# Bias products issued ahead of their operand's wait, and a new order of steps on four engines, in a fused two-layer gated cross-attention kernel

## The chip, the cores and the metric

One core of one Trainium2 chip runs the whole program in one launch. The metric is device microseconds (us) of one execution, lower is better. The profile's span (first to last instruction) is 2.4 us shorter than the same execution's time.

## The reference, cut to what is computed

1024 tokens (2 batches of 512) of width 128, 32 context rows for each batch, 16 heads of 8. Everything is float32.

```python
def reference(x, ctx, mask, g_xattn, g_ffn, ...):
    x = x + tanh(g_xattn[0]) * L0_xattn(layernorm(x), ctx)        # A: cross attention, softmax over 32 keys
    x = x + tanh(g_ffn[0])   * L0_ffn(layernorm(x))               # B
    x = x + tanh(g_xattn[1]) * L1_xattn(layernorm(x), ctx, mask)  # C: cross attention, masked
    x = x + tanh(g_ffn[1])   * L1_ffn(layernorm(x))               # D
    return x

def L0_ffn(x):                                   # B
    h = rmsnorm(x, gamma1)
    q = h @ Wq + bq;  k, v = split((h @ Wdown + bdown) @ Wup + bup)
    out = softmax(q k^T / sqrt(8), over the 16 heads of one token) v
    x = x + (out @ Wo + bo)
    h2 = rmsnorm(x, gamma2);  gate = softmax(h2 @ Wg + bg)         # 8 experts
    return x + sum_e gate[e] * (h2 @ We[e])

def L1_ffn(x):                                   # D
    router = softmax(x @ Wr + br)                                  # 64 experts
    fs = grouped_top_k(router)        # sorts each expert's column over all tokens, groups of 64
    h = silu(x @ Wup + bup) * (x @ Wgate + bgate) * fs
    return h @ Wdown + fs @ bdown
```

## The kernel before, in words

The 1024 tokens are 8 tiles of 128, one token on each partition. Up to the sort, every tile goes through the stages A, B, C and the beginning of D (to the router's scores). The sort needs the scores of all tiles, so it starts when the last tile's scores are there. After it come the hidden products, the choice of groups and the down products; the change doesn't touch those.

The part ahead of the sort is cut into steps. A step has two letters and the number of its tile, 0 to 7. Four engines have a part of each step: PE multiplies into one of eight PSUM banks, ACT copies out or takes exponentials, DVE reduces and adds, POOL takes broadcast products. The table `ORDER` lists, for each engine, in which order it issues its parts. An engine works through its row strictly in order, and each part begins with the waits for its inputs (`read_out`, or `wait_ge` on a semaphore) and for its bank (`bank_free`). So a part whose input is late holds all that stands behind it on its engine.

The steps that the prediction speaks of, in the order in which a tile meets them:

- AP: stage A's projection with its bias (`project_o`, PE), added to x on DVE; ACT then takes the scales of the next norm (`scales_b`, L652 to L659).
- BN: POOL normalises the tile (L533). BY: PE transposes it, ACT copies it.
- BK: PE makes q, k, v with their bias (`heads_qkv`, L942), ACT copies them (L701).
- BQ: POOL's product of q and k (L542). BR: DVE reduces it (L1221 and on), ACT takes the exponential (L709).
- BA: POOL's product of these and v (L552). BE and BO: DVE sums and reduces it (L1245, L1250).
- BP: PE projects with a bias (`project_o`), DVE adds (L1262 and on). BH: ACT takes the rms norm (L714 to L721). BT: PE transposes it, ACT copies it (L727).
- BL: the gate's logits with their bias (`gate_logits`). BF and BG: ACT makes four gated copies each (L740), BX and BZ: PE transposes them.
- BM: the experts' 16 matmuls (L971), added on DVE (L1278 and on), and the next norm's rstd on ACT (L644, L646). CN: POOL normalises for stage C (L561).
- CS: PE's scores, and on DVE a mask, a maximum and a subtraction (L1181, L1184, L1187). CP: stage C's projection with its bias. DN: DVE normalises for stage D. DL: the router's logits with their bias (`router`).

A bias is a matmul of its own: `bias(dst, row)` multiplies a one-row selector with the bias row into the bank (`start=True`), and the real product is accumulated on it (`stop=True`). Every float32 matmul shows as two passes. In the kernel before, such a part first waits for everything, the product's operand too, and then issues both:

```python
bank_free(pe, "BL", t)
read_out(pe, "BT", t)
bias(pW[:, 256:256 + E0], brow[:, BG:BG + E0])
mm(pW[:, 256:256 + E0], h2T[:, :], wg[:, :], start=False, stop=True).then_inc(filled["W"], 1)
```

Of the kernel before, what the change touches and what calls it, by code (L numbers as in the profile page):

```python
# [44 lines left out]
def gated_layers(nc, a, out):  # L45
# [24 lines left out]
    with ExitStack() as ctx:  # L70
# [71 lines left out]
        def shared(*dims):  # L142
            n = 1
            for d in dims:
# [185 lines left out]
                CY1 BO5 AP7 CQ1 BP5 BT4 BL4 BM3 CT0 BY7 BT5 CS1 BK7 BL5 CV0 BX4 CY2 CO0 CP0 CQ2 BZ4 BO6 BP6 BM4 BX5 CY3 CS2  # L330
                CT1 CQ3 BT6 BZ5 BL6 CV1 CT2 CO1 BM5 DY0 BX6 CP1 BO7 CV2 DL0 BP7 CO2 BZ6 CY4 CS3 BM6 DY1 CP2 BT7 DL1 CY5 CT3
                BL7 CQ4 CV3 DY2 CS4 CO3 BX7 CY6 CP3 CQ5 BZ7 CQ6 BM7 DY3 CT4 DL2 CS5 CV4 DL3 CY7 CQ7 CS6 CO4 CT5 CS7 CV5 CP4
                CT6 CO5 CV6 CT7 CP5 CO6 DY4 CV7 CP6 DL4 CO7 CP7 DY5 DY6 DL5 DL6 DY7 DL7
            """,
            "scalar": """
                AY0 XR0 AQ0 SU0 AY1 AQ1 AS0 SU2 AT0 AY2 AS1 AQ2 SU4 AT1 AO0 AY3 AS2 AP0 AT2 AQ3 AO1 BY0 AP1 AS3 BK0 AY4 AO2
                AT3 BY1 SU1 AP2 BK1 AQ4 AO3 BY2 BR0 BK2 AP3 AY5 AS4 AQ5 AT4 BR1 AY6 AO4 AQ6 AS5 BY3 BK3 BO0 AT5 AP4 AY7 AQ7
                BR2 BH0 BY4 BT0 BO1 BL0 AO5 BF0 AS6 BH1 BK4 BG0 BT1 BX0 AP5 BZ0 BR3 BL1 BF1 AS7 BO2 AT6 BY5 BM0 BG1 BX1 BK5
                BR4 BZ1 BH2 AT7 BT2 BO3 BL2 BF2 BG2 BX2 BR5 AO6 BH3 BM1 AP6 BT3 CY0 BZ2 CQ0 BO4 BL3 BF3 BG3 BY6 BX3 BK6 CS0
                AO7 BM2 CY1 BO5 BH4 AP7 BT4 BZ3 BH5 CQ1 BR6 BL4 BY7 BT5 BM3 CT0 BF4 BK7 BL5 CS1 CO0 CY2 BG4 BX4 BF5 BO6 BZ4  # L340
                BG5 CQ2 CP0 BX5 CY3 BR7 BH6 CT1 BT6 CS2 BM4 BZ5 BL6 CQ3 BF6 CO1 CT2 BG6 DY0 BM5 BO7 BX6 CP1 DL0 CO2 BZ6 BH7
                CY4 DY1 CS3 BT7 BM6 CY5 CP2 CT3 BL7 CQ4 BF7 DY2 BG7 CO3 CY6 BX7 CS4 CQ5 BZ7 CP3 CQ6 DL1 DY3 CT4 BM7 DL2 CY7
                CS5 CQ7 DL3 CO4 CT5 CS6 CT6 CS7 CO5 CP4 CT7 CO6 DY4 CP5 CO7 CP6 DL4 DY5 DY6 CP7 DL5 DL6 DY7 DL7
# [1153 lines left out]
```

## Time and profile before

| what | us |
|---|---|
| median of the 2 runs (lowest, highest) | 317.07 (316.28, 317.86) |
| the profiled execution's own time | 314.96 |
| its span | 312.6 |
| busy: PE, DVE, ACT, POOL | 252.7, 233.0, 134.3, 107.7 |
| first hidden product on PE (end of the part ahead of the sort) | 179.5 |

The profile is of one execution, taken by the hardware. Times in its rows count from the first instruction. Idle time of an engine stands in brackets at the instruction that ended it, with what it had waited for. "issue" there means that nothing in the profile shows a wait. The granted clock is TensorE's, as a share of 2.4 GHz.

### The profile page before, as it was taken

What the parts mean: (1) busy time and instruction counts of PE and PEld (TensorE: products, weight loads), DVE (VectorE), ACT (ScalarE), POOL (GpSimd) and SP (SyncE); (2) the same over time, 40 slices, a digit from 0 to 9 for tenths busy, and PEclk for the clock granted to TensorE, in tenths of its full rate; (3) what the DMA queues carried; (4) which work ended last, traced back from release to release, by engine and by line L of the source; (5) the groups of instructions that cost most, each with busy time, mean ns of one, the idle gap of its engine ahead of it and who ended that gap; (6) DMA issues with size and microseconds to landing.
All of it is one profiled execution on the core that took longest, in us unless ns stands there. A gap on an engine that the chain in (4) does not pass through costs nothing.

```text
span 312.6 us, 4198 instructions
## 1 busy us (share of the span) xinstructions
PE 252.7 (81%) x1266; PEld 181.5 (58%) x1266; DVE 233.0 (75%) x547; ACT 134.3 (43%) x419; POOL 107.7 (34%) x83
## 2 busy tenths in 40 slices
...
DMA packets 12375, 5.92 MB, mean 19 GB/s; under 512 B 3099, under 2 KB 11842, under 8 KB 12354
## 3 DMA queue, kind: packets, MB, share of 16 engines
...
q8 instruction: 10, 0.16, 0.2%
...
q10 hardware_dynamic: 580, 0.00, 0.1%
...
## 4 chain that ended last, share of the span: by engine, by line
PE 52%; DVE 23%; POOL 10%; issue 8%; ACT 4%; DMA 1%; SPq 0%; DVEq 0%; ACTq 0%; POOLq 0%
PE pE L1083 10%; PE pS L1008 9%; PE pE L1008 8%; POOL products L542 6%; PE pO L971 4%; PE pS L884 3%; POOL products L552 3%; PE pO L906 2%; DVE mx L1184 2%; DVE pS L1181 2%; PE pS L1066 2%; PE pS L798 2%; DVE pE L1221 1%; DVE gsb L1391 1%; PE pW L798 1%
## 5 line engine op out<-in xcount | busy, mean ns | idle before, releaser
L542 POOL TENSOR_TENSOR products<-hg_low 128x2048 f32<-128x2048 f32 x8 | 36.0, 4501 | 9.7 <-ACT hg_low L701 9.7
L552 POOL TENSOR_TENSOR products<-eB,hg_low 128x2048 f32<-128x2048 f32 x8 | 35.9, 4492 | 6.8 <-ACT eB L709 6.8
L785 ACT ACTIVATE silu<-pS,bug 128x512 f32<-128x512 f32 x32 | 21.9, 687 | 32.0 <-PE pS L1008 31.9
L1008 PE MATMUL pS<-yTD,w_up_gate 128*128 128x512 f32 x64 | 34.0, 613 | 1.2 <-issue 1.2
L1008 PE MATMUL pE<-yTD,w_up_gate 128*128 128x512 f32 x64 | 33.7, 609 | 0.9 <-DVE hg_low L1345 0.9
L587 POOL TENSOR_TENSOR fs<-gt,rT 128x512 f32<-128x512 f32 x1 | 1.3, 1279 | 82.2 <-DVE fsr L1443 82.2
L971 PE MATMUL pO<-we,gsb 128*128 128x128 f32 x128 | 21.9, 343 | 1.7 <-DVE o L1204 0.9
L971 PEld LDWEIGHTS pO<-we,gsb 128*128 128x128 f32 x128 | 20.9, 254 | 3.9 <-issue 2.8
L884 PE MATMUL pS<-hg_low,qT 128*128 128x512 f32 x32 | 21.2, 750 | 2.0 <-ACT qT L677 1.9
L1008 PEld LDWEIGHTS pS<-yTD,w_up_gate 128*128 128x128 f32 x64 | 12.6, 198 | 16.7 <-issue 16.2
L1008 PEld LDWEIGHTS pE<-yTD,w_up_gate 128*128 128x128 f32 x64 | 12.2, 194 | 16.4 <-issue 13.3
L1336 DVE TENSOR_TENSOR sorts<-sorts 128x256 f32<-128x256 f32 x47 | 20.6, 438 | 0.5
L798 PE MATMUL pW<-brow,row 128*128 128x128 f32 (+1 forms) x68 | 16.5, 328 | 5.4 <-ACT h2T L727 3.5
L740 ACT ACTIVATE allgs<-h,gex 128x128 f32<-128x128 f32 x64 | 20.1, 392 | 0.1
L1221 DVE TENSOR_REDUCE pE<-products 128x256 f32<-128x2048 f32 x8 | 18.3, 2289 | 2.0 <-POOL products L542 1.9
L1337 DVE TENSOR_TENSOR sorts<-sorts 128x256 f32<-128x256 f32 x47 | 19.6, 417 | 0.0
L1083 PEld LDWEIGHTS pE<-wdn,hg_low 128*128 128x128 f32 x128 | 18.5, 209 | 0.7
L1245 DVE TENSOR_REDUCE pE<-products 128x128 f32<-128x2048 f32 x8 | 18.2, 2276 | 0.6 <-POOL products L552 0.6
L1083 PE MATMUL pE<-wdn,hg_low 128*128 128x128 f32 x128 | 18.6, 293 | 0.0
L798 PEld LDWEIGHTS pW<-brow,row 128*128 128x128 f32 x68 | 12.6, 229 | 9.1 <-issue 5.1
L1083 PE MATMUL pE<-wdn,hg_high 128*128 128x128 f32 x128 | 17.4, 275 | 0.0
L1083 PEld LDWEIGHTS pE<-wdn,hg_high 128*128 128x128 f32 x128 | 16.7, 192 | 0.4
...
## 6 DMA issues: line engine op xcount, KB each, us to landing
...
```

Of the source, the lines that this page charges most:

```text
L542: nc.gpsimd.tensor_tensor(prod[:, t % 2, :].rearrange("p (h g d) -> p h g d", h=H, g=H), q.unsqueeze(2).to_broadcast([P, H, H, HD]), k.uns ...
L552: nc.gpsimd.tensor_tensor(prov[:, t % 2, :].rearrange("p (h d g) -> p h d g", h=H, d=HD), w.unsqueeze(2).to_broadcast([P, H, HD, H]), v.un ...
L740: ins = nc.scalar.activation(hgate[:, k, :], h2[:, t % 2, :], ACT.Copy, scale=gex[:, t % 2, k:k + 1])
L785: nc.scalar.activation(silu[:, u % 4, :], pS[b][:, :], ACT.Silu, bias=bug[:, 0, c:c + 1]).then_inc(silu_done, 1)
L798: mm(dst, row0[:, :], row, start=True, stop=False)
L884: mm(score_bank[place[s + "S", t]][:, :], qT[:, l, t % 2, :], kblk[l][:, b, :, :].rearrange("p h k -> p (h k)")).then_inc(filled[place[s + ...
L971: m = mm(pO[:, P:2 * P], hgateT[:, k * P:(k + 1) * P], we[:, k, :], start=k == 0, stop=k == E0 - 1)
L1008: return mm(dst, weights, yTD[:, b * HALF:(b + 1) * HALF])
L1083: m = mm(pE[b][:, tokens], hidden_values(c, b)[:, tokens], wdn[:, c, :], start=c == 0 and j == 0, stop=c == NC - 1 and j == TB - 1)
L1221: v.tensor_reduce(score_ps, prod[:, t % 2, :].rearrange("p (s d) -> p s d", d=HD), AX.X, ALU.add).then_inc(redqk, 1)
L1336: steps.mark(v.tensor_tensor(dlo, lo, hi_back, ALU.max))
L1337: steps.mark(v.tensor_tensor(dhi, hi, lo_back, ALU.min))
```

## The change

Four PE parts (AP, BP and CP in `project_o`, BK, BL, DL) now wait for their bank, issue the bias, and only then wait for the product's operand. Before tile 0's parts, the waits for the loaded bias rows stand ahead of the bias. The number of matmuls is the same. `ORDER` has new rows for all four engines.

```diff
@@ ORDER, the second line of "tensor"; all four rows are new
-                AP1 AS3 BK0 AO2 AY4 AT3 BY1 AP2 SU1 BK1 AV3 AQ4 AO3 AS4 BY2 AP3 BK2 AY5 AQ5 AT4 AS5 AV4 AY6 AO4 AQ6 AP4 BY3
+                AT2 BK0 AY4 AV2 BY1 AO2 AQ4 AP2 AS4 BK1 AT3 BY2 AY5 AV3 AQ5 SU1 AT4 AS5 AY6 AO3 AP3 AQ6 BK2 AV4 AT5 AS6 AO4
@@ project_o
                 bank_free(pe, step + "P", t)
-                read_out(pe, step + "O", t)
-                if (stage, t) == (1, 0):
-                    pe.wait_ge(ld_rows[2], 16 * 5)
+                if t == 0:
+                    pe.wait_ge(ld_rows[min(stage, 1) * 2], (32, 16 * 5, 16 * 5)[stage])
                 at = (BO0, BOF, BO1)[stage]
                 w = (wT[0][:, 3, :], fo[:, :], wT[1][:, 3, :])[stage]
                 bias(pW[:, 0:D], brow[:, at:at + D])
+                read_out(pe, step + "O", t)
                 mm(pW[:, 0:D], oT[:, stage, t % 2, :], w, start=False, stop=True).then_inc(filled["W"], 1)
@@ heads_qkv
                 bank = score_bank[place["BK", t]]
+                bank_free(pe, "BK", t)
                 if t == 0:
-                    for k in (4, 5):
-                        read_out(pe, "SU", k)
+                    read_out(pe, "SU", 5)
+                    pe.wait_ge(ld_rows[2], 16 * 5)
+                bias(bank[:, 0:3 * D], brow[:, BQKV:BQKV + 3 * D])
+                if t == 0:
+                    read_out(pe, "SU", 4)
                     pe.wait_ge(scaled0, 3)
-                    pe.wait_ge(ld_rows[2], 16 * 5)
-                bank_free(pe, "BK", t)
                 read_out(pe, "BY", t)
-                bias(bank[:, 0:3 * D], brow[:, BQKV:BQKV + 3 * D])
                 mm(bank[:, 0:3 * D], yT[:, 1, t % 2, :], wqkv[:, :], start=False, stop=True).then_inc(filled[place["BK", t]], 1)
@@ gate_logits; router is changed in the same way
                 bank_free(pe, "BL", t)
+                bias(pW[:, 256:256 + E0], brow[:, BG:BG + E0])
                 read_out(pe, "BT", t)
-                bias(pW[:, 256:256 + E0], brow[:, BG:BG + E0])
                 mm(pW[:, 256:256 + E0], h2T[:, :], wg[:, :], start=False, stop=True).then_inc(filled["W"], 1)
```

Line numbers of the changed kernel are one higher from `heads_qkv`'s product on (L942 becomes L943).

Three places show what the new rows move. On PE, in the words of the table, the part around BK6 read `CQ0 BO4 CS0 BM2 BY6 BX3 BK6` and now reads `CS0 BL3 BZ2 AV7 BY6 BO4 BK6 BP4 AO7 BX3 BM2`; and `BY7 BT5 CS1 BK7` became `BY7 BM3 CY2 CS1 BT5 CV0 BL5 BX4 BK7`.

POOL before, from BQ5 to BQ6: L542 is a BQ, L552 a BA, L561 a CN, L533 a BN.

```order
L542 TENSOR_TENSOR products<-hg_low 128x2048
L552 TENSOR_TENSOR products<-eB,hg_low 128x2048
L561 TENSOR_SCALAR yC<-x_tok,mv,rstd 128x128
L552 TENSOR_TENSOR products<-eB,hg_low 128x2048
L533 TENSOR_SCALAR hg_low<-x_tok,mv,ustd 128x128
L561 TENSOR_SCALAR yC<-x_tok,mv,rstd 128x128
L542 TENSOR_TENSOR products<-hg_low 128x2048
```

POOL after the change, from CN0 to BQ6:

```order
L561 TENSOR_SCALAR yC<-x_tok,mv,rstd 128x128
L542 TENSOR_TENSOR products<-hg_low 128x2048
L552 TENSOR_TENSOR products<-eB,hg_low 128x2048
L533 TENSOR_SCALAR hg_low<-x_tok,mv,ustd 128x128
L552 TENSOR_TENSOR products<-eB,hg_low 128x2048
L561 TENSOR_SCALAR yC<-x_tok,mv,rstd 128x128
L542 TENSOR_TENSOR products<-hg_low 128x2048
```

CN0 now stands ahead of BQ5, and BN6 ahead of BA5.

ACT before, from CY3 (L671) to BT6 (L727): the exponential BR7 (L709) stands ahead of tile 6's norm BH6 (L714 to L721).

```order
L671 ACTIVATE yT<-pTA 128x128
L709 ACTIVATE eB<-sB 128x256
L714 ACTIVATE sq,ssq<-xp 128x128
L716 ACTIVATE lns<-ssq,eps 128x1
L718 ACTIVATE rms<-lns 128x1
L721 ACTIVATE h<-xp,rms 128x128
L689 ACTIVATE silu<-pE 128x512
L727 ACTIVATE h2T<-pTB 128x128
```

ACT after the change, from BH6 to BR7:

```order
L714 ACTIVATE sq,ssq<-xp 128x128
L716 ACTIVATE lns<-ssq,eps 128x1
L718 ACTIVATE rms<-lns 128x1
L721 ACTIVATE h<-xp,rms 128x128
L644 ACTIVATE lnv<-mv,eps 128x1
L646 ACTIVATE rstd<-lnv 128x1
L727 ACTIVATE h2T<-pTB 128x128
L709 ACTIVATE eB<-sB 128x256
```

BR7 now stands behind BH6, BM4 (L644, L646) and BT6.

DVE before, from BO7 (L1245, L1250): BM5 (L1278 to L1150) and CP1 (L1212) follow it; CS3 stands 18 rows behind BO7's first.

```order
L1245 TENSOR_REDUCE pE<-products 128x128
L1250 TENSOR_TENSOR o<-pE,rec 128x128
L1278 RECIPROCAL grec<-gsum 128x1
L1282 SCALAR_TENSOR_TENSOR x_tok<-pO,grec,x_tok 128x128
L1146 BN_STATS st<-x_tok 128x6
L1150 BN_AGGR mv<-st 128x2
L1212 SCALAR_TENSOR_TENSOR x_tok<-pW,tg,x_tok 128x128
```

DVE after the change, from CS3 (L1182 to L1188) to BO7 (L1246, L1251), with DN0, BM5 and BE7 between:

```order
L1182 COPY_PREDICATED pS<-maskt,neg 128x512
L1185 TENSOR_REDUCE mx<-pS 128x16
L1188 TENSOR_TENSOR silu<-pS,mx 128x512
L1160 TENSOR_SCALAR yD<-x_tok,mv,rstd 128x128
L1279 RECIPROCAL grec<-gsum 128x1
L1283 SCALAR_TENSOR_TENSOR x_tok<-pO,grec,x_tok 128x128
L1147 BN_STATS st<-x_tok 128x6
L1151 BN_AGGR mv<-st 128x2
L1236 TENSOR_REDUCE den<-eB 128x16
L1240 RECIPROCAL rec<-den 128x16
L1246 TENSOR_REDUCE pE<-products 128x128
L1251 TENSOR_TENSOR o<-pE,rec 128x128
```

CS3 and BM5 now stand ahead of BO7.

## Rows read from the trace of the kernel before

**Rows 1.** Busy time by stage: window, its length, each engine's busy us (x), granted clock.

```profile
35.00:130.00 95.00, 74.09 (x394) 56.45 (x392) 79.65 (x161) 63.75 (x229) 80.08 (x27) 0.86 0.02 5
130.00:180.00 50.00, 42.31 (x240) 35.84 (x240) 33.03 (x97) 27.76 (x99) 8.92 (x6) 0.77 0.00 1
```

**Rows 2.** Waits up to 180 us: waiter <- awaited: total us, times, longest.

```profile
POOL yC L561 <- ACT rstd L646: 22.8, 3, 11.5
...
POOL products L542 <- ACT hg_low L701: 9.7, 2, 7.8
...
POOL products L552 <- ACT eB L709: 6.8, 3, 4.0
```

**Rows 3.** Timeline of POOL, 88 to 129 us: start, us, instruction, idle before.

```profile
88.75 4.49 POOL L552 TENSOR_TENSOR products<-eB,hg_low 128x2048 f32<-128x2048 f32 x1 [0.58 <-ACT eB L709]
93.22 0.79 POOL L533 TENSOR_SCALAR hg_low<-x_tok,mv,ustd 128x128 f32<-128x128 f32 x1
...
102.56 4.50 POOL L542 TENSOR_TENSOR products<-hg_low 128x2048 f32<-128x2048 f32 x1 [7.78 <-ACT hg_low L701]
...
110.84 4.50 POOL L552 TENSOR_TENSOR products<-eB,hg_low 128x2048 f32<-128x2048 f32 x1 [2.22 <-ACT eB L709]
115.29 4.53 POOL L542 TENSOR_TENSOR products<-hg_low 128x2048 f32<-128x2048 f32 x1
...
124.61 4.48 POOL L552 TENSOR_TENSOR products<-eB,hg_low 128x2048 f32<-128x2048 f32 x1 [4.01 <-ACT eB L709]
```

**Rows 4.** Timeline of PE, 96 to 102 us: BM2, BY6, and BK6's product.

```profile
96.77 3.09 PE L971 MATMUL pO<-we,gsb 128*128 128x128 f32 x16
99.70 0.27 PE L863 MATMUL pTA<-ident,hg_low 128*128 128x128 f32 x1
...
101.15 0.81 PE L942 MATMUL pS<-wqkv,yT 128*128 128x384 f32 x2
```

**Rows 5.** Timeline of ACT, 91 to 128 us: part of AP6, BR7, BT6, BM4.

```profile
91.86 0.19 ACT L655 ACTIVATE ustd<-lnu 128x1 f32<-128x1 f32 x1
...
124.11 0.42 ACT L709 ACTIVATE eB<-sB 128x256 f32<-128x256 f32 x1
...
126.23 0.28 ACT L727 ACTIVATE h2T<-pTB 128x128 f32<-128x128 f32 x1
...
127.77 0.29 ACT L644 ACTIVATE lnv<-mv,eps 128x1 f32<-128x1 f32 x1 [0.47 <-DVE mv L1150]
```

**Rows 6.** Timeline of DVE, 129 to 140 us: BO7, BM5, CS3.

```profile
129.65 2.28 DVE L1245 TENSOR_REDUCE pE<-products 128x128 f32<-128x2048 f32 x1
...
133.57 0.35 DVE L1282 SCALAR_TENSOR_TENSOR x_tok<-pO,grec,x_tok 128x128 f32<-128x128 f32 x1 [1.24 <-PE pO L971]
...
134.28 0.18 DVE L1150 BATCH_NORM_AGGREGATE mv<-st 128x2 f32<-128x6 f32 x1
...
137.97 0.75 DVE L1181 COPY_PREDICATED_SCALAR pS<-maskt,neg 128x512 f32 x1
...
139.49 0.69 DVE L1187 TENSOR_TENSOR silu<-pS,mx 128x512 f32<-128x512 f32 x1
```

**Rows 7.** Timeline of PE and its weight loads, 172 to 180 us: CP7, DL7, first hidden product.

```profile
172.33 0.77 PE L798 MATMUL pW<-brow,row 128*128 128x128 f32 x2 [0.46 <-ACT oT L695]
...
172.68 0.55 PEld L929 LDWEIGHTS pW<-wT,oT 128*128 128x128 f32 x2
...
172.89 0.64 PE L929 MATMUL pW<-wT,oT 128*128 128x128 f32 x2
...
177.28 0.66 PE L798 MATMUL pS<-brow,row 128*128 128x64 f32 x2 [0.80 <-ACT yTD L671]
...
177.73 0.64 PE L982 MATMUL pS<-wr,yTD 128*128 128x64 f32 x2
...
179.52 2.05 PE L1008 MATMUL pS<-yTD,w_up_gate 128*128 128x512 f32 x2 [1.15 <-issue]
```

**Rows 8.** Timeline of PE, BK0's bias, the first of its form.

```profile
31.97 1.49 PE L798 MATMUL pS<-brow,row 128*128 128x384 f32 x2
```

More of the change, by code:

```diff
@@ L330, in gated_layers @@
[L330 to L333, printed above, removed]
+                AY0 SV0 AQ0 SU0 AY1 AS0 AQ1 AY2 AS1 AQ2 AT0 SU2 AS2 AY3 SU5 AV0 AT1 SU4 AQ3 AV1 AO0 AP0 SU3 AS3 AO1 AP1 BY0
@@ L334, in gated_layers @@
+                CS2 CQ3 CV1 CS3 BT6 BZ5 CO1 BL6 BM5 CT2 DY0 BX6 DL0 CP1 CY4 CV2 BZ6 BO7 BP7 CO2 DY1 CT3 CP2 CY5 BM6 CQ4 BT7
+                CV3 DY2 BL7 CS4 DL1 CY6 CO3 BX7 CQ5 CP3 CQ6 CS5 BZ7 CT4 BM7 DY3 DL2 CV4 CS6 CO4 CY7 CT5 CP4 CQ7 CV5 CS7 CO5
+                CT6 DL3 CV6 CP5 CT7 CO6 CV7 CP6 CO7 DY4 CP7 DL4 DY5 DL5 DY6 DY7 DL6 DL7
             """,
             "scalar": """
-                AY0 XR0 AQ0 SU0 AY1 AQ1 AS0 SU2 AT0 AY2 AS1 AQ2 SU4 AT1 AO0 AY3 AS2 AP0 AT2 AQ3 AO1 BY0 AP1 AS3 BK0 AY4 AO2
@@ L337, in gated_layers @@
[L337 to L340, printed above, removed]
@@ L341, in gated_layers @@
[L341 to L343 removed]
+                AY0 AQ0 AY1 XR0 AQ1 SU0 AY2 AS0 AQ2 SU2 AT0 AS1 AY3 AT1 SU4 AO0 AS2 AQ3 AP0 AO1 BY0 AT2 AP1 BK0 AY4 BY1 AO2
+                AQ4 AS3 AP2 BK1 AT3 BY2 AS4 AY5 AQ5 BR0 AT4 SU1 AY6 AO3 AP3 AQ6 BK2 AS5 BR1 AT5 AO4 BO0 BY3 AP4 BH0 BT0 AY7
@@ new lines, in gated_layers @@
+                BL0 BO1 BK3 BG0 BF0 AO5 AQ7 BR2 BH1 BY4 BX0 AS6 BT1 BR3 BK4 AP5 BZ0 BL1 BF1 BO2 BG1 BH2 BM0 BY5 AT6 BT2 AS7
+                BK5 BX1 BL2 BO3 CY0 BZ1 AT7 BR4 AO6 BH3 BG2 CQ0 BF2 BR5 BT3 BX2 BM1 AP6 BZ2 BY6 BL3 BO4 BF3 BK6 BG3 AO7 BH4
+                BX3 CS0 CY1 BZ3 BO5 BT4 CT0 AP7 CQ1 BL4 BY7 BM2 BH5 BR6 BT5 BF4 BG4 BX4 BK7 BZ4 BL5 CO0 BF5 CY2 BM3 CS1 BX5
+                CQ2 BO6 BG5 CY3 CT1 CP0 CQ3 BH6 BM4 BT6 BR7 BZ5 BL6 CO1 CS2 BF6 CT2 BM5 DY0 BG6 CY4 BX6 CS3 BO7 CP1 BZ6 CO2
@@ L348, in gated_layers @@
-                AP6 BO4 BE5 BL3 AV7 BO5 CS0 BM2 BP4 AP7 BP5 BR6 BL4 BM3 BE6 CS1 BL5 CV0 BO6 CP0 BR7 BP6 CS2 BM4 BE7 DN0 BL6
-                CV1 BO7 BM5 CP1 CV2 DL0 BP7 DN1 DW0 CS3 BM6 CP2 DL1 BL7 DN2 CV3 CS4 CP3 DN3 DW1 BM7 DL2 CS5 CV4 DL3 DW2 CS6
-                CS7 CV5 CP4 DW3 CV6 DN4 CP5 CV7 CP6 DL4 DN5 DN6 CP7 DW4 DL5 DN7 DL6 DW5 DW6 DL7 DW7
+                AN0 AN1 AN2 AN3 XS0 SV0 AS0 AS1 XN0 SU5 AV0 AS2 AV1 AP0 SU3 AS3 AP1 AV2 AP2 AS4 BR0 AV3 BE0 AS5 AP3 BR1 AV4
+                BO0 AP4 BE1 BP0 BO1 BL0 AV5 BR2 BP1 AS6 BR3 BE2 AP5 BE3 BL1 BO2 AS7 BP2 BM0 BO3 BL2 BR4 AV6 BP3 BR5 BE4 AP6
```

17 lines of the change are left out of this document (10 added, 7 removed).

## The prediction

> **What bounds the kernel now.** I read the busy time by stage first. From 35 to 130 us, POOL is busy for 80 of 95 us and DVE for 80, PE for 74: three engines in lockstep, none quite full. From 130 to 180 us PE is busy for 42 of 50, DVE for 33, POOL for 9, with a granted clock of 0.77 [rows 1]. The reader is to see that the first stage is set by the alternation of POOL's products with what other engines do between them, and the second by latency: one tile's steps after another, with no engine to blame. Whatever stands after the first hidden product at 179.52 us [rows 7] takes 312.6 - 179.5 = 133.1 us and isn't changed. So the whole answer is how much earlier or later that product starts.
>
> Next I read who waits for whom. POOL's products wait for ACT's copy of q, k, v for 9.7 us in all, 7.8 of it once, and for ACT's exponential for 6.8 us, 4.0 of it once [rows 2]. The timeline of POOL says where: 7.78 us ahead of BQ6, 2.22 ahead of BA6, 4.01 ahead of BA7 [rows 3]. Together with the 0.58 us ahead of BA5 these 14.6 us are all that can be won on POOL, and only if nothing else holds the last tile. BA7 ends at 124.61 + 4.48 = 129.1, and from there to the first hidden product it is 50.4 us of the last tile's chain, with other tiles' steps in between.
>
> **A, tile 7's exponential on ACT.** This is the move that I take to cost most. BR7 began at 124.11, and BA7 waits for it. In the new row it stands behind BH6, BM4 and BT6. In the run of before the copy of BT6 ended at 126.23 + 0.28 = 126.51 [rows 5]. BH6 hangs on tile 6's projection, which DVE adds directly after BR7's reductions in both orders, so BT6 can hardly come sooner. BR7 would then start 126.51 - 124.11 = 2.4 us later, and so would BA7. If BM4's two short rows are late too, it is 127.77 + 0.29 - 124.11 = 3.95 us; DVE's new row has BM4 ahead of BR7, so I take 2.4. It is nothing if BP6 and BH6 come early. **A = +2.4 (0 to +3.95).** The Trainium skill's page "TensorE: Matmul & The Clock Gate" (Architectural detail, engine queue depths) says that ACT and DVE are strictly first in, first out, while PE may pull weight loads forward; by it ready work never passes the waiting norm, and the sum is the one that I use.
>
> **B, POOL's wait ahead of BQ6.** PE did BM2 (3.09 us) ahead of BY6, and BK6 after both [rows 4]; the new row puts BM2 behind BK6. That brings BK6's product from 101.15 + 0.81 = 101.96 to about 98.9, its copy to 99.4, and BQ6 from 102.56 to about that: 3.1 us. On POOL itself BN6 now stands ahead of BA5 and must wait for ustd of AP6, ready at 91.86 + 0.19 = 92.05 [rows 5]. With that BN6 would end at 92.9, BA5 run to 97.4, CN1 to 98.2: BA5 is 4.1 us later than its 88.75 [rows 3], but BQ6's 99.4 still holds. What remains of it at BQ7 is another matter. BK7 now stands behind BX4, whose gated copies on ACT come after BR6's exponential and BT5. So BQ7 follows the exponential by a chain through both engines, where before it followed BA6 without a gap (115.29 after 110.84 + 4.50). I let that chain eat the gain. **B = 0 (-3.1 to 0).** Elsewhere POOL's products only change places with each other (BA1 with BQ2, BA3 with BQ4), each 4.5 us either way. CN0 ahead of BQ5 is a new wait, with BQ5 and all later products behind it; it costs nothing as long as BM0's rstd is ready, and I count it with the rivals. KB0 ahead of SC0 and the later XR0 and XN0 fall into time in which POOL and DVE wait for stage A anyway. SP's transfers stand as they stood, in the same order.
>
> **C, work that is moved ahead of BO7 on DVE.** In the run of before BO7 starts at 129.65, and DVE does BM5 (0.89 us from 133.57 to 134.46) and CS3 (2.21 us, 137.97 to 140.18) behind it, in the middle of tile 7's chain [rows 6]. In the new row both stand ahead of BO7. While BA7 is late by A, DVE has room for them: it was idle for 1.24 us there even so. Tile 7's way to the end then has one CS and one BM less in it: 2.21 + 0.89 = 3.1 us. **C = -3.1 (0 if PE rather than DVE sets that stretch).**
>
> **D, the bias ahead of the wait.** It can only save where PE stood idle until the operand came and the step lies on the last chain. At BP7 and BL7 PE was busy without a gap up to the bias, so there is nothing to hide it in. At CP7 PE had waited 0.46 us for ACT, and the product starts 172.89 - 172.33 = 0.56 us behind the bias; at DL7 it had waited 0.80 us, and the distance is 177.73 - 177.28 = 0.45 us [rows 7]. Here those waits cover the bias whole or nearly so. **D = -1.0.** If BP7 and BL7 come to wait as well, it is -1.5 (half of CP7's 0.56 us each, an estimate for twice the clock). The other end: the product's weight load, which lay under the bias (it starts at 172.68, 0.21 us ahead of its product), is then no longer covered, and 0.2 us of each saving is lost: -0.6. The Trainium skill's same page (Step-by-step: what each phase is for) says that PE loads the next weights while a matmul runs; by that rule the load, here the awaited operand itself, loses its cover, and the sum would end 0.4 us higher.
>
> **E, the start.** BK0's bias took 1.49 us [rows 8] with the first POOL product waiting for it; behind the new order it runs while ACT copies BY0. But a product that starts 1.5 us sooner meets POOL's later waits of 14.6 us, which soak it up. **E = 0 (-1.5 to 0).**
>
> Sum: 2.4 + 0 - 3.1 - 1.0 + 0 = -1.7 us. The profiled execution would come from 314.96 to 313.3; it ran 2.1 us below the median of the runs shown, so for the median I say 317.07 - 1.7 = 315.4 us, about half a per cent.
>
> **The rivals.** *Faster: the late exponential is swallowed.* If BP6 and BH6 come early enough, A is 0; half of B is kept (-1.5), C and the long D hold (-3.1, -1.5), and half of E: -0.8. That is -6.9, 310.2 us. For it speaks that the three waits of POOL are long and each is ended by another engine's place in a row, which is what a row can mend. Against it: both of the last two products hang on parts that were moved back (BK7, BR7).
>
> *Slower: DVE waits for CS3 with BO7 behind it.* CS3 is a new wait ahead of BO7. In the run of before its scores reached DVE only at 137.97. If PE gets to CS3 at a time p, DVE is through CS3 at p + 2.2, through DN0, BM5 and BE7 (about 1.9 us together, an estimate from the 0.89 us of BM5 and two like it) at p + 4.1; BO7 then starts at p + 4.1 instead of 129.65, and with C and D off (-4.1) the end moves by p - 129.65. At the old p that is +8.3 us, 325.4 us. It decides from p = 136 on, where it is +6.3. For it: the granted clock of 0.77 and a PE that was busy for 42 of 50 us. Against it: PE's new row has CS3 well ahead, before BT6 and BZ5, and its inputs (CN3, done by POOL before BA7) are early.
>
> *It does nothing.* The biases fill gaps that tile 7 doesn't feel, and A and C cancel: 317 us.
>
> **How the numbers follow.** The forecast has a chance of 0.50, the faster rival 0.28, the slower one 0.16, no effect 0.06. Two per cent, which is about what a measurement of this kernel can tell from no change, is 6.3 us: 310.7 and 323.4 us. The faster rival lies beyond it, and a little of the forecast: faster 0.30. The slower one and a little more: 0.17. Within 2%: 0.53. The forecast's own bounds: with all low ends -3.1 - 3.1 - 1.5 - 1.5 = -9.2, with all high ends 3.95 - 0.6 = +3.4, so it reaches some 308 to 320.5. The range takes in the faster rival and leaves most of the slower one out: 308 to 322.
>
> **What the profile after would show.** A: ACT's exponential of tile 7 directly behind the copy of h2T, and POOL idle for 5 us or more ahead of the last L552. B: BQ6's idle time gone or below 5 us, that of L552 before it grown. C: CS3's three rows and BM5 on DVE ahead of the last L1246, without idle time before them; idle time there with "PE pS" as its end is the slower rival. D: at CP7 and DL7 the bias starts before ACT's copy ends, and the product right after it. The prediction is wrong where the last L552 starts before 124.6 us, or where the first hidden product starts more than 6 us away from 178.

## The result, and the profile after

The changed kernel takes 293.4 us (median of 11 runs, 292.7 to 298.8) against 316.0 us of the kernel before: a ratio of 0.936, with an interval of 0.932 to 0.941. The forecast was 315.4 us with a range of 308 to 322. The kernel is faster by 6.4%, which is more than any case that I had worked out; it lies beyond even the faster rival's 310.2. Some executions of a kernel run 1.5% or more above its fastest, at a lower granted clock, and the ratios and their intervals leave these out.

The profiled execution of the changed kernel ran 291.7 us, with a span of 289.9 us (312.6 before). First its busy time by stage, in the columns of [rows 1] (behind the length: PE, PE's weight loads, DVE, ACT, POOL, then the granted clock). I cut the stages at events rather than at round times: from POOL's first product BQ0 to the end of its last, BA7; from there to the first hidden product; and the rest.

```profile
29.41:119.96 90.55, 70.56 (x416) 52.40 (x415) 82.45 (x164) 66.18 (x234) 79.50 (x27) 0.94 0.08 17
119.96:157.52 37.56, 31.80 (x220) 25.68 (x221) 30.29 (x97) 25.89 (x93) 9.71 (x8) 1.00 0.00 1
157.52:289.90 132.38, 110.47 (x527) 71.81 (x527) 101.20 (x222) 25.45 (x37) 2.63 (x2) 0.87 0.02 5
```

The kernel before, cut at the same two events:

```profile
35.19:129.08 93.89, 73.21 (x389) 56.00 (x389) 78.76 (x157) 62.84 (x224) 79.30 (x27) 0.85 0.02 4
129.08:179.52 50.44, 42.52 (x244) 35.82 (x243) 33.88 (x101) 28.48 (x102) 9.70 (x8) 0.78 0.00 1
```

So the 22.7 us of span went from four places: 5.8 us ahead of BQ0 (35.2 to 29.4), 3.3 us between BQ0 and the end of BA7, **12.9 us in the last stretch** (50.4 to 37.6, called the tail from here on), and 0.7 us behind it. The tail's granted clock went from 0.78 to 1.00, and PE's busy time in it from 42.5 to 31.8 us. POOL's own busy time is the same to 0.2 us.

The waits of POOL that answer [rows 2] (waiter, awaited: us in total, times, longest; here of the whole program):

```profile
POOL yC L561 <- ACT rstd L646: 20.4, 4, 9.9
...
POOL hg_low L533 <- ACT ustd L655: 8.0, 4, 3.2
POOL products L552 <- ACT eB L709: 7.4, 3, 5.6
```

The wait for the copy of q, k, v (L542) is gone. The timeline of POOL shows it at BQ6, which answers the 102.56 of [rows 3]:

```profile
85.90 4.52 POOL L552 TENSOR_TENSOR products<-eB,hg_low 128x2048 f32<-128x2048 f32 x1
...
91.15 4.53 POOL L542 TENSOR_TENSOR products<-hg_low 128x2048 f32<-128x2048 f32 x1
...
100.12 4.50 POOL L552 TENSOR_TENSOR products<-eB,hg_low 128x2048 f32<-128x2048 f32 x1 [1.48 <-ACT eB L709]
104.58 4.52 POOL L542 TENSOR_TENSOR products<-hg_low 128x2048 f32<-128x2048 f32 x1
...
115.45 4.51 POOL L552 TENSOR_TENSOR products<-eB,hg_low 128x2048 f32<-128x2048 f32 x1 [5.57 <-ACT eB L709]
```

BQ6 at 91.15 follows the work ahead of it without a wait (7.78 us before), BQ7 at 104.58 follows BA6 directly, as before, and of the products' long waits only BA7's grew, from 4.01 to 5.57 us.

### The profile page after: what moved, and what is told of

Same layout as the page of the kernel before. It is cut to its first block, busy times and chain, and to the rows that moved or that the text cites. A ratio compares the mean times of both kernels' runs of the same rounds, so it can differ in the third digit from the quotient of the medians.

```text
span 289.9 us, 4154 instructions
## 1 busy us (share of the span) xinstructions
PE 233.7 (81%) x1266; PEld 164.6 (57%) x1266; DVE 233.4 (81%) x547; ACT 134.5 (46%) x419; POOL 108.0 (37%) x83
## 4 chain that ended last, share of the span: by engine, by line
PE 45%; POOL 23%; DVE 16%; issue 9%; ACT 4%; DMA 1%; SPq 1%; DVEq 0%; POOLq 0%; ACTq 0%
POOL products L542 11%; PE pE L1084 10%; PE pS L1009 9%; POOL products L552 9%; PE pE L1009 9%; PE pO L906 2%; PE pS L1067 2%; POOL hg_low L533 1%; PE pS L884 1%; PE pO L972 1%; DVE gsb L1392 1%; DVE sorts L1337 1%; DMA hg_low<-in_L_xattn_Wo 1%; DVE hg_low L1160 1%; PE pTA L863 1%
## 5 line engine op out<-in xcount | busy, mean ns | idle before, releaser
L552 POOL TENSOR_TENSOR products<-eB,hg_low 128x2048 f32<-128x2048 f32 x8 | 36.0, 4506 | 7.4 <-ACT eB L709 7.4
L542 POOL TENSOR_TENSOR products<-hg_low 128x2048 f32<-128x2048 f32 x8 | 36.1, 4511 | 0.0
L1246 DVE TENSOR_REDUCE pE<-products 128x128 f32<-128x2048 f32 x8 | 18.2, 2270 | 0.8 <-POOL products L552 0.8
L1084 PEld LDWEIGHTS pE<-wdn,hg_low 128*128 128x128 f32 x128 | 17.8, 202 | 0.7
L1084 PE MATMUL pE<-wdn,hg_low 128*128 128x128 f32 x128 | 17.8, 285 | 0.0
L884 PE MATMUL pS<-hg_low,qT 128*128 128x512 f32 x32 | 17.7, 637 | 0.0
L972 PE MATMUL pO<-we,gsb 128*128 128x128 f32 x128 | 15.8, 277 | 1.7 <-ACT gsb L747 1.5
L972 PEld LDWEIGHTS pO<-we,gsb 128*128 128x128 f32 x128 | 14.9, 192 | 2.1 <-issue 2.1
L798 PE MATMUL pW<-brow,row 128*128 128x128 f32 (+1 forms) x68 | 14.0, 287 | 0.5 <-DVE pE L1263 0.5
L561 POOL TENSOR_SCALAR yC<-x_tok,mv,rstd 128x128 f32<-128x128 f32 x8 | 6.4, 803 | 20.4 <-ACT rstd L646 20.4
```

The source lines that it names most:

```text
L542: nc.gpsimd.tensor_tensor(prod[:, t % 2, :].rearrange("p (h g d) -> p h g d", h=H, g=H), q.unsqueeze(2).to_broadcast([P, H, H, HD]), k.uns ...
L552: nc.gpsimd.tensor_tensor(prov[:, t % 2, :].rearrange("p (h d g) -> p h d g", h=H, d=HD), w.unsqueeze(2).to_broadcast([P, H, HD, H]), v.un ...
L884: mm(score_bank[place[s + "S", t]][:, :], qT[:, l, t % 2, :], kblk[l][:, b, :, :].rearrange("p h k -> p (h k)")).then_inc(filled[place[s + ...
L972: m = mm(pO[:, P:2 * P], hgateT[:, k * P:(k + 1) * P], we[:, k, :], start=k == 0, stop=k == E0 - 1)
L1084: m = mm(pE[b][:, tokens], hidden_values(c, b)[:, tokens], wdn[:, c, :], start=c == 0 and j == 0, stop=c == NC - 1 and j == TB - 1)
L1246: v.tensor_reduce(oraw, prov[:, t % 2, :].rearrange("p (s g) -> p s g", g=H), AX.X, ALU.add).then_inc(redav, 1)
```

## The experiments

Times are ratios to the kernel before, with their intervals; one per cent is 3.2 us. Where I give times inside a run, they are of its one profiled execution.

### Which half of the change: the bias, or the order

```diff
 # e1_old_ahead: rows of before, functions of the change (bias ahead of the wait)
 # e2_new_behind: rows of the change, functions of before (bias behind the wait)
```

> The old rows of ORDER, the bias ahead of the operand's wait. Order theory (the new rows remove waits by themselves): 314 to 317 us, ratio to before 0.99 to 1.00, granted clock near before's 0.86. Path theory (each bias leaves the chain of waits): the 9.7 + 3.5 + 2.5 + 1.6 + 1.0 + 0.8 + 0.8 = 19.9 us that PE idled ahead of a bias hides some of the biases, 306 to 311 us, the clock as before. Clock theory (the biases fill PE's waits, TensorE stays at its upper level): 296 to 305 us with a mean granted clock above 0.90.

> The new rows of ORDER, the bias behind the wait as in the kernel before. Order theory: 293 to 298 us, ratio 0.93 to 0.945. Path theory: 303 to 308 us, clock above 0.9. Clock theory: 305 to 316 us, and the granted clock falls back to 0.85 to 0.88.

Measured: e1 0.993 (0.989 to 0.997), e2 0.960 (0.955 to 0.964). The order alone is worth 4.1%, the bias alone 0.7%, both 6.4%: together more than their sum. So the bias ahead of its wait (the hoist, from here on) gains 2 us among the old rows and 7 us among the new ones.

### Is it the bias leaving the path, or PE having more to do

```diff
+            def filler(dst, row):
+                mm(dst, row0[:, :], row, start=True, stop=True)
...
                 bank_free(pe, "BL", t)
+                filler(pW[:, 256:256 + E0], brow[:, BG:BG + E0])
                 read_out(pe, "BT", t)
                 bias(pW[:, 256:256 + E0], brow[:, BG:BG + E0])
```

e3 has this with the rows of before, e4 with the new ones, at the four places of the change: the bias product is issued ahead of the wait and again behind it. The path is as long as without the hoist, but PE has something to do while it waits.

> The old rows; the bias is issued twice, once ahead of the wait as a filler whose sum is overwritten, and once behind the wait as in the kernel before. So the path behind each wait is that of before, and only PE's activity differs: 96 matmul passes or so more. Clock theory: 298 to 308 us, clock above 0.90. Path theory and order theory: 316 to 322 us, for the filler only adds work to PE.

> The new rows, the bias issued twice in the same way. Clock theory: 293 to 297 us, as with the change. Path theory: 303 to 310 us, as with the new rows and the bias behind the wait. Order theory: 294 to 299 us, and no difference to the new rows with the bias behind the wait.

Measured: e3 0.998 (0.993 to 1.002), e4 0.943 (0.939 to 0.949). With the old rows the extra products bring nothing that shows in the time. With the new rows e4's ratio is 1.6% better than e2's, and the change's 0.7% better still, which the two intervals hardly tell apart. But e4's ratio goes by two of its four runs, 295.1 and 295.3 us; the other two took 300.0 and 300.3, no less than e2's (299.5 to 302.0). Its trace is of the 300.0 us run, and the tail there is 43.7 us at a granted clock of 0.87, longer than e2's 42.0 at 0.88. So a product in PE's gap can give the larger part of the hoist's gain without a shorter path, but not in every run, and no trace shows how.

### Where along the program: the front and the tail

```diff
 # e5_front_new: bias ahead; each row as in the change up to POOL's BQ0, then as before. PE:
-BK0 AY4 AV2 BY1 AO2 AQ4 AP2 AS4 BK1
+BK0 AY4 AV2 AO2 AT3 BY1 AP2 SU1 BK1
 # e6_tail_new: bias ahead; as before up to the end of BA7, then as in the change. DVE:
-DN0 BL6 CV1 BO7 BM5 CP1 CV2 DL0
+DN0 BL6 CV1 CS3 BM5 BO7 CP1 CV2
 # e7_tail_old: as in the change up to the end of BA7, then as before. DVE:
-BO7 CP1 CV2 DN1 BP7 DL0 CP2 BM6
+BO7 CP1 CV2 DL0 BP7 DN1 DW0 BM6
```

> The bias ahead of the wait; the new rows up to the first POOL product BQ0, the old rows behind it. In the changed kernel BQ0 starts at 29.4 us, in the run with the old rows and the bias ahead at 34.2. The prediction's term E (POOL's later waits soak the front up): 310 to 313 us, as with all old rows. Rival, the front is carried to the end: 305 to 308 us, 4.8 less.

> The bias ahead of the wait; the old rows for all that had started when BA7 ended, the new rows for what is left. The prediction's C (what is gained behind BA7 comes from CS3 and BM5 having been moved ahead of BO7, that is from before this cut): 310 to 313 us, no gain. Rival, the order of the tail itself gives the 9 us by which the stretch from BA7 to the first hidden product is shorter: 301 to 304 us.

> The bias ahead of the wait; the new rows up to the end of BA7, the old rows for what is left. If C holds: 293 to 296 us, the old tail loses nothing of what the new rows had already done by then. Rival, the order of the tail is the gain: 301 to 305 us.

Measured: e5 0.980 (0.973 to 0.986), e6 0.982 (0.975 to 0.988), e7 0.972 (0.964 to 0.979). To be read against e1's 0.993.

The front alone gains 1.3%, some 4 us. Its profile says how far the gain is carried. POOL's BQ0 and BQ6 in e5, and then the same in e1 (timelines of POOL):

```profile
28.88 4.50 POOL L542 TENSOR_TENSOR products<-hg_low 128x2048 f32<-128x2048 f32 x1
...
97.02 4.50 POOL L542 TENSOR_TENSOR products<-hg_low 128x2048 f32<-128x2048 f32 x1 [7.35 <-ACT hg_low L701]
```

```profile
34.25 4.50 POOL L542 TENSOR_TENSOR products<-hg_low 128x2048 f32<-128x2048 f32 x1 [0.92 <-ACT hg_low L701]
...
102.29 4.50 POOL L542 TENSOR_TENSOR products<-hg_low 128x2048 f32<-128x2048 f32 x1 [7.23 <-ACT hg_low L701]
```

From BQ0 to BQ6 it is 68.1 us in one and 68.0 in the other, and the wait ahead of BQ6 is as long as it was. The 5.4 us of the start came through whole: the first hidden product is at 171.5 in e5 and 176.8 in e1.

The tail's rows alone (e6) gain 1.1% over e1; taking them out of the change (e7) costs 3.6%, some 11 us. e7 keeps CS3 and BM5 ahead of BO7, so these 11 us are in what follows BO7, on which I had put nothing at all but D's 1.0 us for the hoist.

A single step of the front tried alone, ACT's XR0 put behind AQ0:

```diff
 # e9_xr0_later: as e1, ACT:
-AY0 XR0 AQ0 SU0
+AY0 AQ0 XR0 SU0
```

> The old rows with the bias ahead, and one move of the front alone: on ACT the rest of the layernorm's scales (XR0, eight short rows) behind AQ0 instead of ahead of it. In the run of before AS0 waited until 13.47 us for AQ0's copy, which stood behind XR0. If this wait is the front's gain: BQ0 1.5 to 4 us earlier than 34.2 and 307 to 310 us. If the front's gain is spread over many moves: BQ0 within 1 us of 34.2 and 311 to 313 us.

Measured 0.989 (0.983 to 0.996), which can't be told from e1. The front's gain isn't this one wait; which step or steps make it was not taken further.

### Term A: tile 7's exponential on ACT

```diff
 # e8_br7_first: the change, ACT:
-CP0 CQ3 BH6 BM4 BT6 BR7 BZ5
+CP0 CQ3 BR7 BH6 BM4 BT6 BZ5
```

> The changed kernel with ACT's part of BR7 put ahead of BH6, BM4 and BT6, as it stood before. The prediction's term A: BA7 starts up to 2.6 us earlier (112.9 instead of 115.5) and the whole is 290.5 to 292 us. Rival, the tail is not set by BA7, or BH6 is needed first: 293 to 296 us, no gain or a loss.

Measured 0.925 (0.920 to 0.930), against 0.936 (0.932 to 0.941) of the change: faster by 1.1%, 2.5 us by the medians (290.9 to 293.4), and the fastest version by its ratio. ACT's timeline in the changed kernel, from BH6's first row to BR7, and then BR7 in e8:

```profile
112.97 0.31 ACT L714 ACTIVATE sq<-xp 128x128 f32<-128x128 f32 x1 [0.77 <-DVE xp L1267]
...
114.79 0.28 ACT L727 ACTIVATE h2T<-pTB 128x128 f32<-128x128 f32 x1
114.96 0.41 ACT L709 ACTIVATE eB<-sB 128x256 f32<-128x256 f32 x1
```

```profile
111.81 0.42 ACT L709 ACTIVATE eB<-sB 128x256 f32<-128x256 f32 x1 [0.18 <-DVE sB L1229]
```

In e8 the exponential starts as soon as DVE's scores are there. In the changed kernel DVE had finished them (L1229) at 112.35, and ACT stood idle until 112.97 for BH6's input, yet the exponential started at 114.96, behind BH6, BM4 and BT6. From BQ7 to BA7 it is 8.3 us in e8 and 10.9 in the changed kernel.

### Term B: BM2 behind BK6

```diff
 # e11_bm2_back: the change, PE:
-AV7 BY6 BO4 BK6 BP4 AO7 BX3 BM2 CY1
+AV7 BM2 BY6 BO4 BK6 BP4 AO7 BX3 CY1
 # e15_bm2_old_rows: as e1, PE:
-CS0 BM2 BY6 BX3 BK6 AO7
+CS0 BY6 BX3 BK6 BM2 AO7
```

> The changed kernel with PE's BM2 put back ahead of BY6 and BK6. Step B: BQ6 starts 2 to 3 us later than the 91.1 of the changed kernel. If the chain of products sets the end, the whole is 295 to 296.5 us; if the gain of BQ6 is eaten up to BQ7, as the prediction had it, 293 to 294 us and BQ7 at 104.6 as before the edit.

> The rows of before with the bias ahead (311.6 us by itself), and TensorE's BM2 put behind BK6. Undoing this move in the changed kernel cost 6.8 us. If it works by itself, POOL's idle time ahead of BQ6 (7.8 us) shrinks and the time is 305 us. If what POOL wins there is taken back by its next waits or in the tail, it is 310 to 311 us, and POOL's idle time ahead of the last two products of tiles 6 and 7 grows.

Measured: e11 0.958 (0.950 to 0.965), e15 0.997 (0.993 to 1.002). Undone in the change it costs 2.2% or some 7 us; made alone in the old rows it gains nothing. In e11 POOL waits for the copy of q, k, v again (timeline of POOL, BQ6 and BQ7), and from BQ0 to BA7 it is 92.8 us against 86.0:

```profile
96.55 4.50 POOL L542 TENSOR_TENSOR products<-hg_low 128x2048 f32<-128x2048 f32 x1 [2.04 <-ACT hg_low L701]
...
114.73 4.52 POOL L542 TENSOR_TENSOR products<-hg_low 128x2048 f32<-128x2048 f32 x1 [1.64 <-ACT hg_low L701]
```

Counted from BQ0, BQ6 comes 2.0 us later than in the change, BA6 5.1 and BQ7 6.8: the delay grows behind BQ6, where POOL also waits 2.72 us ahead of BN7 (0.17 in the change).

And e15 shows why one row alone does nothing. On PE, BK6's product now runs ahead of BM2; on ACT, the copy of BK6 (L701) still stands behind the copy of BX3 (L747), whose buffer BM2 has to read first (timeline of PE in e15, then that of ACT):

```profile
100.30 1.08 PE L943 MATMUL pS<-wqkv,yT 128*128 128x384 f32 x2
101.21 1.95 PE L972 MATMUL pO<-we,gsb 128*128 128x128 f32 x16
```

```profile
103.26 0.60 ACT L747 ACTIVATE gsb<-pE 128x512 f32<-128x512 f32 x1 [3.90 <-PE pO L972]
103.75 0.49 ACT L701 ACTIVATE hg_low<-pS 128x384 f32<-128x384 f32 x1
```

The product is done at 101.4, and its copy starts at 103.75. The wait has only moved from PE to ACT. The new row of ACT has BK6's copy ahead of BX3's, and I take that for the other half of the move; the two halves together on the old rows were not run.

### Term C: CS3 and BM5 ahead of BO7

```diff
 # e12_c_undone: the change, DVE (ACT's CS3 and CT3 and PE's CT3 moved along):
-BL6 CS3 DN0 BM5 BE7 BO7 CP1 CV2 DN1 BP7 DL0
+BL6 DN0 BE7 BO7 BM5 CP1 CV2 DN1 BP7 CS3 DL0
```

> The changed kernel with CS3 and BM5 put back behind BO7 on DVE, as they stood before (ACT's CS3 and PE's and ACT's CT3 follow them, so that the rows fit together). Step C of the prediction, 3.1 us: 295.5 to 297 us, and the stretch from BA7's end to the first hidden product 40.5 instead of 37.6 us. If these two are not what the tail gained: 292 to 294.5 us.

Measured 0.955 (0.947 to 0.962): undoing it costs 1.9%, 6 us. The tail is 44.8 us with it undone and 37.6 in the change. (In the profiled execution BQ0 also came 2.1 us later, where nothing was edited; the ratio is the number to go by.) The timeline of DVE in the changed kernel shows that the room was there, and that the rival of a DVE waiting for CS3 did not come true:

```profile
115.97 0.74 DVE L1182 COPY_PREDICATED_SCALAR pS<-maskt,neg 128x512 f32 x1
...
117.48 0.69 DVE L1188 TENSOR_TENSOR silu<-pS,mx 128x512 f32<-128x512 f32 x1
118.09 1.96 DVE L1160 TENSOR_SCALAR yD<-x_tok,mv,rstd 128x128 f32<-128x128 f32 x1
...
120.25 0.35 DVE L1283 SCALAR_TENSOR_TENSOR x_tok<-pO,grec,x_tok 128x128 f32<-128x128 f32 x1
...
121.65 2.24 DVE L1246 TENSOR_REDUCE pE<-products 128x128 f32<-128x2048 f32 x1
```

CS3 (115.97 to 118.17) has no idle time before it and lies whole under POOL's BA7. But DN0, the next row, takes 1.96 us where others of its form take 0.34, and it ends, at 120.05, with BA7 (119.96).

### Does DVE stand still beside POOL

```diff
 # e16_dn0_later: the change, DVE:
-CS3 DN0 BM5 BE7 BO7
+CS3 BM5 BE7 DN0 BO7
```

> The changed kernel with VectorE's DN0 (the router's normalised tokens of tile 0) moved behind BM5 and BE7, still ahead of BO7. In the changed kernel DN0 began 1.9 us before POOL's last product ended and took 1.96 us, where others take 0.34: it ended with that product. If VectorE really stands still there, BM5 and BE7 run under POOL's product, BO7 begins about 1.6 us earlier, and the time is 292 us or a little less. If the 1.96 us is only waiting that BO7 would have had anyway, nothing changes: 293.4 us.

Measured 0.932 (0.926 to 0.938); its interval overlaps that of the change, so the time can't tell the two. The trace can (timelines of POOL and of DVE in e16: BA7, and then DN0 and BO7):

```profile
114.94 4.50 POOL L552 TENSOR_TENSOR products<-eB,hg_low 128x2048 f32<-128x2048 f32 x1 [5.57 <-ACT eB L709]
```

```profile
119.27 0.26 DVE L1160 TENSOR_SCALAR yD<-x_tok,mv,rstd 128x128 f32<-128x128 f32 x1
119.47 2.29 DVE L1246 TENSOR_REDUCE pE<-products 128x128 f32<-128x2048 f32 x1
```

BM5 and BE7 ran under BA7, and BO7 follows 0.03 us after its end, where in the changed kernel it was 1.7 us. So DVE really stood still, and that cost 1.6 us on the path. e12 has the clearest case: there DN0 began half a microsecond into BA7 and took 4.06 us (timelines of POOL and DVE):

```profile
118.70 4.50 POOL L552 TENSOR_TENSOR products<-eB,hg_low 128x2048 f32<-128x2048 f32 x1 [5.57 <-ACT eB L709]
```

```profile
119.22 4.06 DVE L1160 TENSOR_SCALAR yD<-x_tok,mv,rstd 128x128 f32<-128x128 f32 x1
```

### The tail, cut again

```diff
 # e10_tail_old_cs5: as e7, with tile 5's scores earlier. DVE:
-CP3 DN3 DW1 BM7 DL2 CS5 CV4 DL3 DW2 CS6 CS7
+CP3 CS5 DN3 DW1 BM7 DL2 CV4 DL3 CS6 CS7 DW2
 # e13_cut_bg7: as in the change up to BG7, then as before. PE:
-BX7 CQ5 CP3 CQ6 CS5 BZ7 CT4 BM7
+BX7 CQ5 CP3 BZ7 CQ6 BM7 DY3 CT4
 # e14_cut_cs7: as in the change up to CS7, then as before. DVE:
-CV4 DL2 CS6 CP4 CV5 CS7 DL3 DN4
+CV4 DL2 CS6 DL3 DW2 CS7 CV5 CP4
```

> As the run with the new rows up to BA7 and the old tail (305.5 us, 0.972), but CS5 ahead of BM7 on PE, ACT and DVE, and the router scores DW2 behind CS7 on DVE. With the old tail DVE did CS5, DW2, CS6 and CS7 in one go behind BM7, and tile 7's CS7 was done 4.4 us later behind PE's product than with the new tail. Backlog theory: 300 to 302 us. Clock theory (the tail is long since the granted clock fell to 0.74): 304 to 306 us.

> The changed kernel up to tile 7's gated inputs, with the rows of before behind them on every engine (bias ahead as in the changed kernel). Keeping all of the old rows behind tile 7's last POOL product gave 305.5 us. Theory 1, each stretch of the tail keeps its own gain: in that run the stretch from BO7 to BG7 was 3.6 us longer than in the changed kernel, and the rest 9.3 us; so here about 302 us, with BO7 to BG7 at 13.0 us. Theory 2, the gain is made ahead of BG7 (less work is left over, and the clock stays up): about 295 us. Theory 3, it is the last rows alone: 305 us.

> The changed kernel up to tile 7's scores of stage C, with the rows of before behind them. With the whole old tail, the stretch from CS7 to CV7 took 9.9 us, against 5.5 us in the changed kernel, and from there to the first hidden product 10.4 against 7.3. Theory 1, each stretch keeps its own gain: 293.4 + 7.5 = 301 us. Theory 2, the gain is made earlier: about 294 us; then the long stretches were what an earlier backlog left.

Measured: e10 0.964 (0.956 to 0.972), e13 0.962 (0.954 to 0.970), e14 0.946 (0.935 to 0.957). e10 can't be told from e7 (0.972), and its tail is 50.4 us as in e7: that tile 5's scores came late was not the cause. By their medians e13 and e14 lie between e7 and the change (e13's interval overlaps that of e7, e14's that of the change), and each stretch goes in the main by its own rows: up to BG7 e13 takes 12.8 us like the change (13.0; e7 took 16.6), and behind it 29.9 against 22.9 (e7: 32.2). In e14 the stretch from CS7 on, with the old rows, takes 17.0 us against 12.8 in the change; in e7 it took 20.3, so some of its length there was left over from the rows ahead of it, and e14's 296.3 us are less than the 301 of its theory 1. So the gain isn't made in one place; each stretch of the tail has a part.

What the stretches have in common shows in busy time by window. From CS7 to the first hidden product, the change and then e14; from BO7 to BG7, the change and then e2, which has the very same rows with the bias behind the wait:

```profile
144.70:157.50 12.80, 10.03 (x67) 7.69 (x67) 11.40 (x42) 7.61 (x29) 4.29 (x2) 1.00 0.00 1
```

```profile
146.70:163.70 17.00, 12.74 (x64) 10.73 (x62) 11.64 (x42) 7.78 (x29) 3.75 (x2) 0.67 0.00 0
```

```profile
121.60:134.60 13.00, 11.83 (x85) 9.88 (x85) 9.50 (x28) 10.92 (x41) 1.59 (x2) 1.00 0.01 2
```

```profile
124.80:141.70 16.90, 15.38 (x87) 13.93 (x87) 9.75 (x28) 10.99 (x42) 1.59 (x2) 0.71 0.01 1
```

DVE and ACT do nearly the same work in the same time; PE does nearly the same matmuls at a granted clock of 0.67 or 0.71 instead of 1.00, and each stretch is 4 us longer. What PE did before the clock fell can be read in its timeline. In e14:

```profile
150.74 0.33 PE L917 MATMUL pTB<-ident,o 128*128 128x128 f32 x1 [1.99 <-DVE o L1205]
150.91 0.99 PE L906 MATMUL pO<-vblk,silu 128*128 128x36 f32 x8
...
153.32 1.76 PE L906 MATMUL pO<-vblk,silu 128*128 128x36 f32 x8
```

Eight matmuls of L906 took 0.99 us at 150.91, and the next eight 1.76 us at 153.32: the granted clock had fallen from 1.00 (2.4 GHz) to 0.50 (1.2 GHz), and it stayed there to the end of the stretch. Ahead of that PE had waited 1.99 us for DVE's o of tile 5 (step CV5). In the old row this o stands on DVE behind CS7, in the new one ahead of it. And in e2:

```profile
123.27 0.33 PE L863 MATMUL pTA<-ident,yD 128*128 128x128 f32 x1 [1.63 <-DVE yD L1159]
...
125.14 0.66 PE L798 MATMUL pS<-brow,row 128*128 128x64 f32 x2 [1.11 <-issue]
...
127.19 1.76 PE L906 MATMUL pO<-vblk,silu 128*128 128x36 f32 x8
```

The changed kernel at the same place:

```profile
120.10 0.33 PE L863 MATMUL pTA<-ident,yD 128*128 128x128 f32 x1 [1.64 <-DVE yD L1160]
...
121.93 0.43 PE L983 MATMUL pS<-wr,yTD 128*128 128x64 f32 x2 [0.89 <-ACT yTD L671]
...
122.81 0.98 PE L906 MATMUL pO<-vblk,silu 128*128 128x36 f32 x8
```

The same 1.6 us of waiting (for DN0, which stood still beside BA7) comes first in both. Then the router's bias stands behind the second wait in e2 (1.11 us, for which the trace names nothing) and ahead of it in the change (0.89 us), and the same eight matmuls take 1.76 us in e2 and 0.98 us in the change. The granted clock is 0.50 from 125 to 133 us in e2, and 1.00 throughout in the change. That reads as if the product in the gap had held the clock up, but e4's trace, at the same place, speaks against it:

```profile
122.56 0.33 PE L867 MATMUL pTA<-ident,yD 128*128 128x128 f32 x1 [1.62 <-DVE yD L1168]
...
123.17 0.33 PE L802 MATMUL pS<-brow,row 128*128 128x64 f32 x2
124.39 0.69 PE L798 MATMUL pS<-brow,row 128*128 128x64 f32 x2 [0.89 <-ACT yTD L671]
...
126.90 1.76 PE L910 MATMUL pO<-vblk,silu 128*128 128x36 f32 x8
```

It has the two waits of the changed kernel, 1.62 and 0.89 us, and a product (L802) ahead of the second one. Still the clock was 0.50 from 126 to 132 us, and the eight matmuls took 1.76 us. So the clock fell behind waits of PE in e14, e2 and e4, but nearly the same waits left it up in the change: that the waits bring it down is plausible and not shown, and what decides is open.

Over all 18 traces tail and clock go together. The tail is 36.3 to 38.5 us in the four traces whose tail ran at 0.96 to 1.00, 42.0 to 47.7 us in the seven at 0.83 to 0.89, and 47.9 to 50.4 us in the seven at 0.74 to 0.79. This does not say which is the cause. The nearest to a test is e3, which has the path and the rows of before: with the extra products the clock of its tail is 0.89 instead of 0.78, and the tail 47.7 us instead of 50.4. That is 2.7 us of the 12.9 for half of the clock's rise. In the same trace BQ0 comes 4.0 us later than before, which takes the gain away again.

## Why the prediction was wrong

The sum was -1.7 us, and the kernel gained 22.6. The step that failed by most is the reading of the tail: "by latency", "with no engine to blame". On that reading the sum had only C and D there, and nothing for the order of the rows behind BO7, which by e7 are worth some 11 us. The terms follow, with what each measured; the experiments' prices overlap and don't add up.

**E, the start: the step that failed is "POOL's later waits of 14.6 us, which soak it up".** I had taken the waits as slack that an earlier start would fall into. But what POOL waits for there moved forward with the start, and the wait stayed as long as it was (7.35 us in e5, 7.23 in e1): as I read it, the awaited chains through PE, ACT and DVE begin with the same first tiles. A gap on an engine is slack only for what the awaited work doesn't depend on. The size was wrong too: I counted BK0's bias, 1.49 us, and the front as a whole came 5.8 us earlier, by its new rows (e5 against e1: 5.4). With the forecast's E of 0 replaced, some 4 us (by e5's ratio) are explained; the 5.8 us are from one pair of traces, and BQ0 differs by up to 3.9 us between traces with the same rows ahead of it (last section).

**B: the step that failed is "I let that chain eat the gain".** BQ7 followed BA6 without a gap (104.58 after 100.12 + 4.50), as it had done before; the chain of BK7 behind BX4 didn't bite. The low end of B, -3.1 us, was the better choice, and even that was small: e11 puts the move at 7 us, since what follows BQ6 on POOL is held up as well. What I had not seen is that PE's half alone gains nothing (e15), because ACT's row has to let the copy pass too.

**A was right** in place, mechanism and size: BR7 directly behind the copy of h2T, BA7 waiting 5.57 us, 2.5 us lost (e8) where I had said 2.4. The rule of the Trainium skill that I had set beside it (page "TensorE: Matmul & The Clock Gate", Architectural detail), that ready work on ACT doesn't pass work that waits, is borne out: in the change the exponential's scores were ready at 112.35, ACT was idle until 112.97, and the exponential came at 114.96; BA7 follows BQ7 2.6 us later than in e8, where the exponential started as soon as its scores were there.

**C was right in kind and too small.** I counted the work that leaves the path, 3.1 us; undone it costs 6. The tail is 7.2 us longer in that run's trace, at a clock of 0.89; where the other 3 to 4 us come from was not taken apart.

**D was right among the old rows and wrong among the new.** The timelines of PE and of ACT at CP7 and DL7 in the changed kernel, answering [rows 7]:

```profile
152.23 0.49 PE L798 MATMUL pW<-brow,row 128*128 128x128 f32 x2
152.64 0.49 PE L929 MATMUL pW<-wT,oT 128*128 128x128 f32 x2
...
155.79 0.39 PE L798 MATMUL pS<-brow,row 128*128 128x64 f32 x2
156.01 0.39 PE L983 MATMUL pS<-wr,yTD 128*128 128x64 f32 x2
```

```profile
152.31 0.28 ACT L695 ACTIVATE oT<-pTB 128x128 f32<-128x128 f32 x1 [1.25 <-PE pTB L917]
```

At CP7 the bias starts ahead of the copy's end (152.59), and the product 0.05 us behind it, as I said; at DL7 the copy ends at 155.88, and the product follows 0.13 us behind. So the weight load, which I had at 0.2 us once it lost its cover, costs 0.05 to 0.13 us here. In e1 the tail is 1.4 us shorter than before, where I had -1.0. Among the new rows the same hoist gives 2.3% (some 7 us), and in the two shorter runs of e4 most of that came with the bias still on the path. Step D priced the bias only as time on a chain; what it does beside that among the new rows I did not price, and it stays open.

**What the sum left out.** The tail lost 12.9 us, and C and D made 4.1 of it. I had read [rows 1] as "latency, with no engine to blame", and had the granted clock of 0.77 in the same row. It was worth a look of its own: PE was busy for 42.5 of the 50.4 us, so a slower or faster PE was bound to matter there. In the changed kernel the tail has 24 matmuls fewer (moved ahead of BA7's end) and a clock of 1.00; at the old mean of 0.174 us the 220 that are left would have taken 38.3 us, and they took 31.8. By that estimate, which takes all matmuls as alike, the moved work is 4.2 us of PE's busy time and the clock 6.5; busy time is not time on the path, so these are no shares of the 12.9. Then I had treated the terms as independent, so that they add. Taken one at a time they come to 2.2% (B), 1.9% (C), 2.3% (the hoist), 1.3% (the front) and 3.6% (the rows behind BO7), less 1.1% for A: 10.2%, where the whole is 6.4%. And started from the old rows the hoist has 0.7% and B's half on PE nothing: what one part gains depends on which others are there.

**The rivals.** "A is swallowed" was wrong in its reason, and too small. "DVE waits for CS3" was wrong: CS3 started without a wait at 115.97, 4.0 us ahead of BA7's end, far from the 136 from which it would have decided. By the prediction's own test it is wrong where the last L552 starts before 124.6 us or the first hidden product more than 6 us from 178: they started at 115.45 and 157.5. "It does nothing" was wrong.

What stays open: which steps of the front make its 4 to 5.8 us, and how much of the tail is the clock as a cause rather than as a consequence of tighter rows. A run that holds the clock up in the old tail without touching its order or its number of products was not made, and e4's shorter runs have no trace. e8 and e16 each are faster than the change in their trace; the two moves together were not run.
